# A transformer decoder block: four small rearrangements at once (Nyquist row, tables of functions, head sums, negated maxima)

**Profiler page.** One profiled execution on the slowest core, in us unless ns is written; L12 is line 12 of the kernel. 1 busy time (PEld: TensorE's weight loads), 2 busy tenths in 40 slices (PEclk: granted clock), 3 DMA queues, 4 the chain that ended last, 5 costly groups with the idle time before them and its releaser, 6 DMA issues. The chain is left out here.

```text
span 1788.6 us, 33397 instructions
## 1 busy us (share of the span) xinstructions
PE 1660.3 (93%) x13201; PEld 532.6 (30%) x13206; DVE 1485.3 (83%) x1823; ACT 1219.5 (68%) x2134; POOL 271.4 (15%) x218
## 2 busy tenths in 40 slices
PE   6989999999999999999999998999789989899698
PEld 3432222222222222222222233334433323232343
DVE  6789999999999999999999758594686676775645
ACT  3318999999999999999999985663353323234422
POOL 2310000000000000000000011604334334346000
PEclk9658999999999999999999997999989999999699
DMA  4104010020010200201130002120100000000010
GB/s 103 25 8 51 9 21 11 2 29 2 9 23 2 29 2 2 30 2 18 15 83 2 2 1 95 36 71 1 47 1 1 1 1 1 1 21 1 6 32 27
DMA packets 23717, 36.79 MB, mean 21 GB/s; under 512 B 6508, under 2 KB 18382, under 8 KB 22783
## 3 DMA queue, kind: packets, MB, share of 16 engines
q1 hardware_dynamic: 23560, 34.65, 10.1%
HBM read 22.55 MB, written 0.52 MB: 13 GB/s over the span
## 5 line engine op out<-in xcount | busy, mean ns | idle before, releaser
L1272 DVE TENSOR_REDUCE at_mx_sb<-ps 128x2 f32<-128x992 f32 (+1 forms) x832 | 922.3, 1181 | 19.0 <-PE ps L1069 16.7
L1258 ACT ACTIVATE ca_prob_sb<-ps 128x512 f32<-128x512 f32 x1632 | 883.9, 599 | 33.5 <-PE ps L1111 22.2
L1126 PE MATMUL ps<-ca_prob_sb,ca_vs_sb 128*32 128x256 f32 (+1 forms) x6320 | 527.2, 399 | 11.1 <-ACT ca_ao_sb L1210 7.3
L1069 PE MATMUL ps<-ca_ks_sb,ca_qs_sb 48*128 48x496 bf16 (+1 forms) x1664 | 323.2, 385 | 4.6 <-DVE at_mx_sb L1272 3.4
L1111 PE MATMUL ps<-ca_qs_sb,ca_ks_sb 50*128 50x512 bf16 x1632 | 316.1, 388 | 0.0
L2651 ACT ACTIVATE vl_prob_sb<-ps 128x1024 f32<-128x1024 f32 x104 | 104.9, 1009 | 198.0 <-PE ps L2536 192.2
L1126 PEld LDWEIGHTS ps<-ca_prob_sb,ca_vs_sb 128*32 128x32 f32 x6320 | 127.3, 108 | 339.2 <-ACT ca_prob_sb L1258 177.1
L1111 PEld LDWEIGHTS ps<-ca_qs_sb,ca_ks_sb 50*128 50x128 bf16 x1632 | 76.8, 93 | 327.8 <-ACT ca_prob_sb L1258 314.5
L2663 DVE TENSOR_REDUCE vl_mx_sb<-ps 128x2 f32<-128x1024 f32 (+1 forms) x112 | 126.2, 1146 | 53.4 <-PE ps L2514 53.1
L2768 POOL TENSOR_TENSOR vl_total_sb<-vl_total_sb,vl_prob_sb 128x512 f32<-128x512 f32 x96 | 135.4, 1410 | 153.2 <-ACT vl_prob_sb L2651 150.2
L447 POOL PARTITION_ALL_REDUCE im_wsc_sb<-is_sums_sb x1 | 0.5, 492 | 910.1 <-DVE is_sums_sb L440 910.1
(11 more groups left out here) (506 smaller groups left out, 1396.2 us busy)
## 6 DMA issues: line engine op xcount, KB each, us to landing
ca_ks_sb<-im_work_sb SPq DMA_DIRECT2D x14, 306.0 KB
mi_weights_sb<-m_w SPq DMA_DIRECT2D x16, 256.0 KB, 3.1
ca_ks_sb<-im_work_sb SPq DMA_DIRECT2D x14, 204.0 KB
im_work_sb<-ctx_T SPq DMA_DIRECT2D x1, 2401.5 KB, 13.4
mi_even_sb<-c_even SPq DMA_DIRECT2D x1, 2048.0 KB, 9.5
mi_anchors_sb<-c_odd SPq DMA_DIRECT2D x1, 2048.0 KB, 7.9
mi_anchors_sb<-c_odd_back SPq DMA_DIRECT2D x1, 2048.0 KB, 8.0
ca_ao_sb<-ctx_rows SPq DMA_DIRECT2D x3, 576.0 KB, 12.0
```

The source lines that it names most:

```text
L1069: ins = nc.tensor.matmul(A[s % 2][:, h, 0:width], x.qs[64 * h:64 * h + SPLIT_ROWS, g, hf * HALF + qt * P:hf * HALF + (qt + 1) * P], x.ks[g ...
L1126: ins = nc.tensor.matmul(PV[32 * k:32 * k + 32, cols], vs[:, v:v + 32], x.prob[:, (n0 + 2 * (t % 2) + h) % PROBS, cols], start=t < 2 and p ...
L1258: nc.scalar.activation(x.prob[:, n % PROBS, :], score_bank(u, e), ACT.Exp, scale=scale).then_inc(probs, 1)
L1272: nc.vector.tensor_reduce(mx[:, u % 2].rearrange("p (h t) c -> p h t c", h=2)[:, :, qt, c:c + 1], A[s % 2][:, :, 0:width], AX.X, ALU.max). ...
```

**Timings so far.**

| what | value |
|---|---|
| measured time, median of 3 | 1791.2 us (1790.78 to 1796.88) |
| profiled execution, its own time and span | 1790.36 us, span 1788.6 us |
| busy: TensorE, VectorE, ScalarE, GpSimd | 1660.3, 1485.3, 1219.5, 271.4 us |
| attention units 0 to 14, 128.5 to 1006.5 us | TensorE 858.36, VectorE 867.93 and ScalarE 836.57 us of 878.00 |
| last unit, 1030 to 1040 us | TensorE 10.00, ScalarE 9.73 us of 10.00, granted clock 1.00 |
| router product, 1084.40 to 1088.10 us | granted clock 0.50 |
| experts, 1111 to 1229 us | TensorE 116.44 of 118.00 us |

**Task.**

```python
# layer 0, cross attention: 16 heads of 8, 1024 queries, 6404 keys
score = jnp.einsum('bhqd,bhkd->bhqk', q, k) * scale
attn = jax.nn.softmax(score, axis=-1)
out = jnp.einsum('bhqk,bhkd->bhqd', attn, v)
return out.transpose(0, 2, 1, 3).reshape(B, SQ, E) @ wo.T + bo
# then x = layernorm(x + out), and layer 0's experts
router_probs = softmax(x_flat @ gate_w); expert_idx = argmax(router_probs)
for e in range(8):
    h = gelu(x_flat @ w1[e] + b1[e]); y = h @ w2[e] + b2[e]
    out = out + where(expert_idx == e, expert_w, 0.0)[:, None] * y
# layer 1, attention: a long convolution by FFT, then a gate
y = jnp.fft.irfft(jnp.fft.rfft(x, n=n, axis=1) * k_f.T[None], n=n, axis=1)[:, :Lq, :]
# layer 1, cross attention: image rows quantised to int8 steps
qx = jnp.clip(jnp.round(x / i_scale), -128.0, 127.0)
```

**Modification.** VectorE now leaves the negated maximum in `top` in one operation, and GpSimd makes the pair `hl`. The four transposes of a fold become four f32 products with a constant 128x18 matrix that also adds the two blocks of a head; VectorE divides straight from PSUM. Square root is called once on a spare column behind the last sums, and Gelu once behind the router's Exp. The first two expert products are issued ahead of the wait for the router's weights (the logits move to another bank). GpSimd writes the Nyquist row ahead of chunk 10 of the second quantisation instead of behind chunk 12.

```diff
     def quantise(self, pool, layer, aside=None):
         for c, w in im.chunks:
+            if aside is not None and c == 10 * HALF:
+                aside()
...
         def fold(u):
-                pe.wait_ge(folded, u)
+                pe.wait_ge(divided, u)
             pe.wait_ge(sums_out, u + 1)
             for qt in range(4):
-                ins = nc.tensor.transpose(FOLD[:, qt * P:(qt + 1) * P], x.ao[:, u, qt * P:(qt + 1) * P], m.ident[:])
+                ins = nc.tensor.matmul(FOLD[:, qt * W2:(qt + 1) * W2], x.ao[:, u, qt * P:(qt + 1) * P], x.heads[:], start=True, stop=True)
...
         sums(NU - 1)
+        nc.scalar.activation(x.warm[:, 1:2], m.eps[:], ACT.Sqrt)
...
         def maxima(u):
             dve.wait_ge(max_done, slot(u, TICKS - 1) + 1)
             if u:
-                dve.wait_ge(mt_ready, u)
-            m.dve(dve, nc.vector.tensor_reduce(top[:], mx[:, u % 2], AX.X, ALU.max))
-            t2 = top[:].rearrange("p (h q) -> p h q", h=2)
-            m.dve(dve, nc.vector.tensor_scalar(hl[:, :, 0, :], t2, -1.0, None, ALU.mult))
-            nc.vector.scalar_tensor_tensor(hl[:, :, 1, :], t2, -1.0, hl[:, :, 0, :], ALU.mult, ALU.subtract).then_inc(hl_ready, 1)
+                dve.wait_ge(hl_ready, u)
+            nc.vector.tensor_reduce(top[:], mx[:, u % 2], AX.X, ALU.max, negate=True).then_inc(top_ready, 1)
         def fold(u):
             dve.wait_ge(fold_ps, u + 1)
-            m.dve(dve, nc.vector.tensor_copy(s4, o[:, :, 2:4, 0:HD + 1]))
-            nc.vector.tensor_tensor(s4, s4, o[:, :, 0:2, 0:HD + 1], ALU.add).then_inc(folded, 1)
+            s4 = FOLD[:, 0:4 * W2].rearrange("p (c h k) -> p c h k", c=4, h=2)
...
     def gpsimd(pool):
+        for u in range(NU):
+            pool.wait_ge(top_ready, u + 1)
+            if u:
+                pool.wait_ge(mt_ready, u)
+            m.pool(pool, nc.gpsimd.tensor_copy(hl[:, :, 0, :], t2))
+            nc.gpsimd.tensor_tensor(hl[:, :, 1, :], t2, hl[:, :, 0, :], ALU.subtract).then_inc(hl_ready, 1)
...
-        lp = m.ps[:, 0, 0:TT * NE].rearrange("p (t e) -> p t e", e=NE)
+        lp = m.ps[:, 4, 0:TT * NE].rearrange("p (t e) -> p t e", e=NE)
...
             pe.wait_ge(layers.vis_out, n_chunks)
+            ups(0, 0, 2)
             pe.wait_ge(w_ready, 1)
...
-                ups(e)
+                ups(e, 0 if e else 2, 2 * FC)
...
             nc.scalar.activation(ex[:], ex[:], ACT.Exp).then_inc(ex_out, 1)
+            nc.scalar.activation(warm[:, 4:5], m.eps[:], ACT.Gelu)
...
+            def last_column():
+                pool.wait_ge(x_ps, 4)
+                pool.wait_ge(alt_in, 16)
+                m.pool(pool, nc.gpsimd.memset(even[:, :, HALF:HALF + 1], 0.0))
+                nc.gpsimd.tensor_copy(even[0:1, 0, HALF:NT], alt[:]).then_inc(patched, 1)
             layers.quantise(pool, 0)
-            layers.quantise(pool, 1)
-            pool.wait_ge(x_ps, 4)
...
+            layers.quantise(pool, 1, last_column)
...
+        "c_heads": np.tile(np.eye(64, dtype=f)[:, [*range(HD + 1), *range(32, 33 + HD)]], (2, 1)),
```

More of the change, by code:

```diff
@@ L564, in img_finish, with quantise @@
         m.dve(dve, nc.vector.tensor_scalar(im.avg[:], im.avg[:], 1.0 / KV, None, ALU.mult))
-    def quantise(self, pool, layer):
+    def quantise(self, pool, layer, aside=None):
         s, im, m, nc = self, self.im, self.m, self.m.nc
@@ L626, in __init__ @@
         self.bq, self.bo = sb("bq", [P, 1]), sb("bo", [P, P])
-        self.warm = sb("warm", [P, 1])
+        self.warm = sb("warm", [P, 2])
+        self.heads = sb("heads", [P, 2 * (HD + 1)])
         self.wq0, self.cols0, self.first = sb("wq0", [P, P]), sb("cols0", [P, 3]), sb("first", [P, 2, HALF], BF16)
@@ L789, in sync @@
         for dst, src in ((m.padm, "c_pad"), (x.wv, "ca_wv"), (x.wq, "ca_wq"), (x.wq0, "ca_wq0"), (x.cols0, "ca_cols0"), (x.bq, "ca_bq"), (x.wo, "ca_wo"),
-                         (x.bo, "ca_bo")):
+                         (x.bo, "ca_bo"), (x.heads, "c_heads")):
             sp.dma_start(dst[:], a[src]).then_inc(x.w_in, 16)
@@ L941, in scalar @@
         act.wait_ge(memset, 1)
-        nc.scalar.activation(x.warm[:], ones[:, 0:1], ACT.Sqrt)
+        nc.scalar.activation(x.warm[:, 0:1], ones[:, 0:1], ACT.Sqrt)
         keys.top(act, 0)
@@ L979, in attention @@
     mt = sb("mt", [16, P], BF16)
-    odd, rec = sb("odd", [P, 2, 8, HD + 1]), sb("rec", [P, 2, 8])
+    rec = sb("rec", [P, 2, 8])
+    W2 = 2 * (HD + 1)
     att = sb("att", [P, TT, P])
@@ L984, in attention @@
     (q_ps, q_full, q_top, q_low, v_ps, v_sb, v_ones, scores, probs, values, max_ps, max_done,
-     hl_ready, rows_in, sums_out, atr, fold_ps, folded, divided) = (m.sem("at_" + n) for n in (
+     hl_ready, rows_in, sums_out, atr, fold_ps, top_ready, divided) = (m.sem("at_" + n) for n in (
          "q_ps", "q_full", "q_top", "q_low", "v_ps", "v_sb", "v_ones", "scores", "probs",
-         "values", "max_ps", "max_done", "hl_ready", "rows_in", "sums_out", "atr", "fold_ps", "folded", "divided"))
+         "values", "max_ps", "max_done", "hl_ready", "rows_in", "sums_out", "atr", "fold_ps", "top_ready", "divided"))
     acp = [m.sem(f"at_acp{i}") for i in range(2)]
@@ L1153, in value_tile @@
             if t == 0:
-                pe.wait_ge(x.w_in, 128)
+                pe.wait_ge(x.w_in, 144)
             if t % 4 == 0:
@@ L1286, in fold @@
             dve.wait_ge(fold_ps, u + 1)
-            o = FOLD.rearrange("p (c s k) -> p c s k", c=4, s=4)
-            s4 = odd[:, u % 2].rearrange("p (c h) k -> p c h k", h=2)
-            m.dve(dve, nc.vector.tensor_copy(s4, o[:, :, 2:4, 0:HD + 1]))
-            nc.vector.tensor_tensor(s4, s4, o[:, :, 0:2, 0:HD + 1], ALU.add).then_inc(folded, 1)
-            dve.wait_ge(folded, u + 1)
+            s4 = FOLD[:, 0:4 * W2].rearrange("p (c h k) -> p c h k", c=4, h=2)
             r = rec[:, u % 2, :]
-            m.dve(dve, nc.vector.reciprocal(r.unsqueeze(2), odd[:, u % 2, :, HD:HD + 1]))
+            m.dve(dve, nc.vector.reciprocal(r.unsqueeze(2), FOLD[:, 0:4 * W2].rearrange("p (e k) -> p e k", k=HD + 1)[:, :, HD:HD + 1]))
             nc.vector.tensor_tensor(att[:, 4 * hf:4 * hf + 4, 16 * g:16 * g + 16].rearrange("p c (h k) -> p c h k", h=2),
@@ L1304, in split_queries @@
             nc.vector.tensor_tensor(x.qp[:, 2, c], q_rest[:, hf, :], x.qp[:, 1, c], ALU.subtract).then_inc(q_low, 1)
-        dve.wait_ge(x.w_in, 128)
+        dve.wait_ge(x.w_in, 144)
         dve.wait_ge(q0_full, 2)
@@ L1343, in gpsimd @@
         nc.gpsimd.tensor_tensor(m.xtok[:], m.xtok[:], x.bo[:].unsqueeze(1).to_broadcast([P, TT, P]), ALU.add)
+        t2 = top[:].rearrange("p (h q) -> p h q", h=2)
+        for u in range(NU):
[4 more added lines that the diff above has]
+            nc.gpsimd.tensor_tensor(hl[:, :, 1, :], t2, hl[:, :, 0, :], ALU.subtract).then_inc(hl_ready, 1)
         image.across(pool)
@@ L1642, in middle @@
         ka, k0, k1 = sb("ka", [P, 1]), sb("k0", [P, 1]), sb("k1", [P, 1])
-        warm = sb("warm", [P, 4])
+        warm = sb("warm", [P, 5])
         tables = KernelTables(m, lambda n, shape, dt=F32: sb("k_" + n, shape, dt), Arena(outer[:]), Arena(anchors[:]))
@@ L1723, in _, with ups @@
         def _(pe):
-            def ups(e):
+            def ups(e, lo, hi):
                 pe.wait_ge(w_in[e % 2], e // 2 * 32 + 32)
-                for i in range(2 * FC):
+                for i in range(lo, hi):
                     c, h, k = i // 2, i % 2, e * 2 * FC + i
@@ L2120, in _ @@
         def _(pool):
-            layers.quantise(pool, 0)
-            layers.quantise(pool, 1)
-            pool.wait_ge(x_ps, 4)
-            pool.wait_ge(alt_in, 16)
-            m.pool(pool, nc.gpsimd.memset(even[:, :, HALF:HALF + 1], 0.0))
-            nc.gpsimd.tensor_copy(even[0:1, 0, HALF:NT], alt[:]).then_inc(patched, 1)
+            def last_column():
[3 more added lines that the diff above has]
+                nc.gpsimd.tensor_copy(even[0:1, 0, HALF:NT], alt[:]).then_inc(patched, 1)
+            layers.quantise(pool, 0)
+            layers.quantise(pool, 1, last_column)
 def vision_attention(m):
```

**Predicted.** TensorE, VectorE and ScalarE were taken as nearly full in units 0 to 14, TensorE as full in the last unit's folds. Terms -5.4 + 4 - 0.2 - 1.3 - 4 - 3.1 = -10 us gave 1781 us, range 1775 to 1787.

**Effect.** Change in run time: -0.5%.

The changed kernel takes 1786.2 us (median of 20 runs, 1777.51 to 1792.89); the kernel before, beside it, takes 1794.9 us (20 runs, 1790.78 to 1801.01). The ratio is 0.995, with a 95% interval of 0.9934 to 0.9967: 0.48% faster, clear of the noise. Runs of one and the same kernel lie up to 15 us apart, since TensorE's clock rises and falls at other moments from run to run; the two profiled executions (1790.36 before, 1791.97 after) therefore say nothing as wholes and have to be compared stretch by stretch.

A forecast was written before the change was run, and what follows sets the result against it.

The forecast's parts named there:

- Two of VectorE's three small operations at a unit's end go to GpSimd: Units 0 to 14: TensorE's 0.80 us stand before the flip shortens by about 0.36 us, 15 times: -5.4 us.
- The fold by f32 products costs TensorE more in the last unit: Last unit, TensorE full: each fold gets about 0.25 us longer, 15 times: +4 us.
- about 0.86 us for eight products against 0.65 us for four transposes: Fold in the last unit: estimated length of eight f32 instructions at clock 1.00 against the old four transposes.
- The forecast's scaling from half the clock: Fold's estimate: the router's 16 instructions took 3.42 us at clock 0.50, so eight at 1.00 take about 0.86 us.
- The strongest way to a slower kernel: Narrow f32 products keep 0.21 us each at full clock, a fold of 1.7 us: +16 us, time 1793 us.
- The stage's end: End of the attention stage: two VectorE operations less give back the last fold's 0.2 us: about -0.2 us.
- The square root's table is loaded early: Layer norm's path: the 1.28 us table load moves under the attention's last products: -1.3 us.
- Gelu's table and the first two expert products early: Behind the router: the third expert product, started at 1097.33, can follow the turned weights at about 1093.2: -4 us.
- the experts behind it are bound by TensorE, so this stays: Experts behind the third product: TensorE bounds them, so the -4 us of the earlier start is kept.
- The Nyquist row ahead of chunk 10: Inverse transform: the 3.12 us wait for the row goes, and the later quantisation end is not waited for: -3.1 us.

The follow-up runs named there:

- the maxima alone: Kernel before with only the maxima's split moved to GpSimd, everything else as before: 1788.35 us (7 runs), ratio 0.996.
- the middle alone: Kernel before plus early tables, early expert products, early Nyquist row and the new constant loaded unused; maxima and fold as before: 1787.52 us, ratio 0.995.

**Why the prediction was right.**

The forecast was 1781 us with a range of 1775 to 1787, a gain of 10 us on the 1791.2 us that the kernel before had shown in three runs; the changed kernel measured 1786.2 us, 8.7 us less than the kernel before beside it (1794.9 over 20 runs). The main cause, in one sum: units 0 to 14 of the attention lose 5.8 to 7.0 us, most of it time in which TensorE stood ahead of the flip, and the stretches from the layer norm to the end of the inverse transform gain 5.6 us or more, while the last unit pays 5.9 us for a fold that costs more than the one it replaced.

The mechanisms held, and part of the closeness is luck. The fold cost 2 us more than forecast and those middle stretches gave 3 us less than forecast in the traces where the clock fell there, while the units gave up to 1.6 us more. The time lies 0.8 us inside the range, since the kernel before turned out 3.7 us slower than its first three runs. And the gain of 0.48% falls just within 0.5%, to which the forecast gave a chance of 0.37, and not beyond it, to which it gave 0.58.

- **Two of VectorE's three small operations at a unit's end go to GpSimd (forecast -5.4 us).** Right. TensorE's stand ahead of the flip fell from 0.80 to 0.39 us, 0.41 us instead of the 0.36 forecast. With this part alone the 14 units between the first sums and the last flip take 804.4 us instead of 809.6, and the whole kernel takes 1788.35 us at a ratio of 0.996. GpSimd's two operations, 0.19 and 0.20 us, end 0.6 us before the flip; what TensorE still waits for is the tick that VectorE runs meanwhile. The stretch ahead of these units, with the first of the 15 flips, became 0.6 to 1.8 us shorter where one stand is 0.4; what makes the rest was not looked into.

- **The fold by f32 products costs TensorE more in the last unit (forecast +4 us).** The mechanism was right, the size too small. The step that was off is "about 0.86 us for eight products against 0.65 us for four transposes": a fold holds TensorE 1.00 us, and the transposes had held it 0.59, since the 0.65 us that the profile gives them reach into the products that follow. Fifteen times 0.41 is 6.2 us; the last unit grew from 59.1 to 65.0. With the old fold put back alone it was 59.5. With each fold's products issued twice it was 78.4, and the kernel 1802.64 us, 16 us above the changed one. The forecast's scaling from half the clock (3.42 us for 16 instructions with 8 columns, so 0.107 us each at the full clock) held: in the changed kernel the router's 16 ran at granted clock 1.00 and held TensorE 1.73 us, 0.108 each. The fold's instructions with 18 columns add hardly more, 0.89 us for eight where each fold is doubled; what the forecast had no term for is 0.11 us that comes once per fold.

- **The strongest way to a slower kernel (products that keep 0.21 us each at the full clock, +16 us) did not come about.** They took 0.125 us there, those 0.11 us shared out among eight.

- **The stage's end (forecast -0.2 us, two VectorE operations less behind the last fold).** Right in direction, about half the size: from the start of the last fold to the transposes behind it 1.67 us instead of 1.78. The longer stretch from the last copy of the sums to the layer norm does not show it, 8.5 us before and after, and 7.3 us in a second trace of the changed kernel whose granted clock was 1.00 there instead of 0.80.

- **The square root's table is loaded early (forecast -1.3 us).** Right: 10.2 us from the layer norm's start to the router's product became 8.6 or 8.7 in all five traces of kernels with this part, 1.6 us less with a load of 1.28 us; the other 0.3 us is not explained. The Trainium skill's page "ScalarE: Activation LUTs", section "What ACT_TABLE_LOAD costs", gives about 1283 ns for the load and 1380 ns more for a drain. The load agrees with the trace's 1.28 us; the drain does not show here, as the square root followed its load without a gap (1078.41 plus 1.28, then 1079.70) and only 1.6 us came free.

- **Gelu's table and the first two expert products early (forecast -4 us).** Right in when the work starts; the step "the experts behind it are bound by TensorE, so this stays" failed in four traces of five. The third product starts 8.41 us after the start of the router's product instead of 12.63, 4.2 us earlier, as argued. But between the early products and the turned weights TensorE stands for 2.77 us, and the granted clock lay at 0.50 (1.2 GHz) until 4 us after the later expert products began: twelve instructions took 7.80 us instead of 5.79, and the stretch from the router to the inverse transform shrank by 2.4 us in that trace. In three further traces with early products they took 7.91 to 8.19 us and the stretch shrank by 2.1 to 2.3. In the fifth the clock was at 1.00 (2.4 GHz) when they began, they took 5.79 us, and the stretch shrank by 6.5 us; 4.6 of these are the earlier start, and 1.9 came behind it, where the clock had been 0.59 for 4 us at the end of the experts before (1229.5 to 1233.5) and was 1.00 in this trace. The forecast counted the time the work starts and not the clock that it runs at.

- **The Nyquist row ahead of chunk 10 (forecast -3.1 us).** Right in the wait, half right in the time. The wait of 3.12 us is gone. The quantisation now ends at 1271.2 us instead of 1267.7, and nothing in the trace waits for it. But the eight products that now run without a pause took 5.37 us in three traces (granted clock 0.57 over the first 4 us in one of them) and 3.67 at 1.00 in two: the stretch gained 1.6 or 3.3 us. With the maxima alone moved, where the wait still stands, the clock was low in the same place, the first four products took 3.65 us, and only 1.34 us of the wait were left: there the wait hides the low clock, and its removal cannot give 3.1 us.

The terms add up. Two short executions, one of each kernel, had the same start-up (128.6 and 128.2 us); their spans differ by 12.6 us, 1788.6 against 1776.0: -0.4 and -1.8 ahead of the first sums, -5.2 in the units, +5.9 in the last unit, -1.2 to the layer norm, -1.6 to the router, -6.5 and -3.3 in the middle, +1.5 behind it. The changed kernel's other trace, where the clock fell in the middle, gained only 2.9 us outside the start-up: -0.6, -5.2, +5.9, 0, -1.6, -2.4, -1.6 and +2.6. The measured 8.7 us lie between. The medians of the partial kernels cannot be added up in this way: beside a kernel before of 1796.81 us the maxima alone gained 8.5, the middle alone 9.3 and all of it 10.0 us. The kernel with the old fold and all other parts would be the best of these by its stretches, 5.5 us below the changed one; its six runs, 1786.0 us at a ratio of 0.9936, do not show that by themselves. Whether the change also alters how often an execution meets the high clock was not settled.

**What to carry to other kernels.**

Cost an operation by the spacing to the next instruction of its engine, not by its busy time: four transposes busy for 0.65 us held TensorE for 0.59, and the eight narrow f32 instructions that did the same and more held it for 1.00. Giving VectorE's work to TensorE did not pay here, because VectorE was not the one that is waited for: over 10 us of the last unit it was busy for 4.44 us and TensorE for all 10. The operations moved from VectorE to GpSimd did pay, because TensorE stood waiting for VectorE there. Where a kernel's runs spread by more than the change is worth, compare stretches between the same instructions: 14 units agreed to 0.1 us in five traces whose spans differed by 20 us. And a wait can hide a low clock: before counting its whole length as a gain, ask at which clock the products behind it will run.

**What the runs showed of the hardware.**

Where the clock first rises differs from run to run and moves a whole execution by about 5 us. In the start-up the same f32 product of two instructions, the second of its kind, took 2.07 us in one trace of the changed kernel and 1.12 in the other (rows of TensorE's timeline of the two traces), with the same work ahead of both; two bf16 instructions behind it took 1.03 and 0.60 us. The first of its kind had started at 16.51 and 16.53 us, this one starts 2.35 us apart, and the first flip came at 133.1 and at 128.2 us. Over all traces the start-up took 128.1 to 128.6 us in four and 133.1 to 134.4 us in three.

```profile
23.11 2.07 PE L694 MATMUL ps<-ca_ao_sb,ca_wk_sb 97*128 97x512 f32 x2
```

```profile
20.76 1.12 PE L694 MATMUL ps<-ca_ao_sb,ca_wk_sb 97*128 97x512 f32 x2
```

The granted clock's column shows 1.00 in both between 20 and 25 us: ahead of the first recorded fall it does not agree with the products' durations, and that the clock is the cause is read from these. The Trainium skill's page "TensorE: Matmul & The Clock Gate", section "What's actually happening", says that the array's default is the halved clock, that activity releases it, and that the moment is not tied to the kernel's start and varies by 500 ns; the two levels and the dependence on the run agree with these traces, but the cost of it here is 4.5 to 6.3 us of start-up rather than half a microsecond.

A removed wait on TensorE is not always worth its length. The products that start earlier behind the router, and the eight that no longer wait 3.12 us in the inverse transform, ran at half the clock for a part of their time in four and in three of five traces, which took back about half of the gain: 2.4 us instead of the 4.2 of the earlier start, and 1.6 instead of 3.3.
